# Attention and routed low-rank layer on one core: the output bias, the split of the third stage's weights and the last vector work put elsewhere

## The chip, the core and the metric

One of the eight cores of a Trainium2 chip runs the whole kernel. The metric is the device time of one execution in microseconds (us), and of several executions the median counts. The core's engines run side by side, each through its own list of instructions in order: TensorE (PE in the profile), with its weight loads listed apart (PEld), VectorE (DVE), ScalarE (ACT), GpSimd (POOL) and SyncE (SP), which here only issues DMAs. They wait for each other through semaphores: an instruction raises one when it is done, and another engine's list holds a wait for a value of it.

## The reference

```
x: (4, 1024, 256)
h  = layernorm(x)                          # no scale, no offset
qkv = h @ W_attn                           # 16 query heads of 16, 4 key heads of 16, 4 value heads of 64
q, k = rope(q), rope(k)
probs = softmax(q k^T / 4)                 # 4 query heads share one key and value head, no mask
x  = x + (probs @ v) @ W_out + b_out
h  = layernorm(x)
gates = softmax(h @ W_router + b_router)   # 6 experts, the two largest gates are kept
x  = x + h @ W_base + b_base + (h @ A_s) @ B_s + sum_e gate_e * (h @ A_r[e]) @ B_r[e]
```

The result must be right to float32 accuracy. So most products are made in three passes, with each operand split into a high half (rounded to the type that TensorE multiplies at full rate) and a low half (the rest).

## The kernel before

Rows of x are held as 32 tiles of 128 rows in `xs`. There are three stages.

The first stage projects the tiles and stores rotated queries and keys to DRAM. It is not touched.

The second stage is attention. It runs over 64 **blocks** (`pb`, 0 to 63), each one pair of heads by 512 queries, and a block has 8 **units** (`kt`, 0 to 7), one for each 128 keys. The unit number over the whole stage is `n = 8 pb + kt`, up to `UNITS - 1 = 511`. In a unit:

- TensorE makes the scores of the first pass for a later unit (L1240), which VectorE reduces to a row maximum (`row_max`, L790) and for every second of which ScalarE sums exponentials (`sum_exp`, L977); then the scores of the second pass for the next unit (L1259), from which ScalarE makes `probs` (L1031); and the product of `probs` with the values (L1272). The first pass runs `LEAD = 14` units ahead, so its last scores come at `n = UNITS - 15`, in the second unit of block 62.
- GpSimd adds up the probabilities of half of the queries (`add_keys`, L620 and L623) in each unit but `kt = 0`. ScalarE may not overwrite a buffer of `probs` before these sums have read it (a ring of 4).
- Once a block: in unit 3 GpSimd makes the next block's shift (`new_shift`, L599), ScalarE rounds it (`high_shift`, L994), GpSimd makes its rest (`low_shift`, L606). In units 5 and 6 the block before is divided by its sums (`invert` on ScalarE, L1002 and L1004; `divide` on GpSimd, L630) and split (`high_context` on ScalarE, L1017; `low_context` on GpSimd, L637). At the end of unit 7 VectorE copies the product out of PSUM (`keep_context`, L806).
- From block 5 on TensorE also multiplies by the output weights in units 0 and 4 (`project`, L1296), and VectorE adds the result to `xs` (`add_output`, L812). Blocks 0 to 4 have no such work. A tile must have its output bias added before (`b_biased`); GpSimd does that, two tiles an instruction, in units 3 and 7 of blocks 0 to 3 (L712), two instructions each time.

The third stage normalises the tiles again and runs the router and the low-rank paths in 16 sets of two tiles (`step`). Its weights `wf` are split into `wf_h` by ScalarE (L1144) and `wf_l` by GpSimd (L718) in block 62. The first two sets' activations are transposed and split (`set_copy` on ScalarE, L384, `set_low` on VectorE, L391) before the second stage ends. Then TensorE finishes the last quarter of the output projection (60 products of L1296), VectorE adds it, takes statistics of the last four tiles (`tile_statistics`, L348, `tile_moments`, L354, of which GpSimd makes `rstd` in `set_rstd`) and the steps follow. In a step VectorE adds the router's bias (`lg`, L740), takes the maximum (L744), ScalarE takes the exponentials (L952), VectorE makes gates and weighted paths (L756 to L780) and the low half of a later set (L391), which TensorE's next transposes (L400) wait for.

The order of all of it is written out by hand in one loop for each engine; each loop tests `kt` and `n`.

## Time and profile before

| | us |
|---|---|
| median of 3 runs | 1186.1 (1185.36 to 1188.09) |
| the profiled execution | 1184.33 |
| its span on the core | 1182.5 |
| TensorE busy | 1148.3 (97%) |
| ScalarE busy | 994.2 (84%) |
| VectorE busy | 849.1 (72%) |
| GpSimd busy | 820.0 (69%) |

The span is what the instructions of the core fill; the execution's own time has 1.8 us around it. Times in the trace count from the start of the span. The first stage ends near 98 us, block 0 runs until 114 us, block 5 begins near 180 us, block 62 near 1077 us and the last steps near 1119 us. A row of the timeline shows what came just before an instruction in brackets: how long its engine sat idle, and who released it. Busy shares are means over stages which differ, so they don't tell what bounds one of them.

### The profile page before, as it was taken

The page shows a single profiled execution, that of the slowest core. Times are in us where ns is not written, and L with a number is a line of the kernel's source. Part 1 is how long each engine was busy: PE and PEld are TensorE (multiplying, and loading weights), DVE is VectorE, ACT ScalarE, POOL GpSimd, SP SyncE. Part 2 cuts the span into 40 slices and gives each one's busy share as a digit, 9 for nine tenths or more (in the row PEclk, how much of TensorE's full clock was granted, in tenths as well). Part 3 has the DMA queues.
Part 4 walks back from the last instruction along what each step waited for, and adds up shares of the span by engine and source line. Part 5 has one row for each costly group of instructions (what it writes and reads, how often), then busy time and mean ns, then how long its engine had stood idle before and what let it go on. Part 6 is the DMA issues. An engine that isn't in the chain of part 4 may idle for free.

```text
span 1182.5 us, 19650 instructions
## 1 busy us (share of the span) xinstructions
PE 1148.3 (97%) x5956; PEld 502.7 (43%) x5956; DVE 849.1 (72%) x1193; ACT 994.2 (84%) x2106; POOL 820.0 (69%) x861
## 2 busy tenths in 40 slices
PE   7898899999999999999999999999999999999998
PEld 6873223333333333333333333333333333333687
DVE  6896667777777777777777777777777777774387
ACT  4567888998999888999989889989998899898564
POOL 6865997677777777677776776777777777778500
PEclk9998999999999999999999999999999999999999
DMA  9934101111111111111111111111111111100012
GB/s 293 290 122 133 48 26 38 42 42 43 42 43 39 34 42 42 42 42 43 39 34 36 37 40 42 42 43 43 42 34 39 42 42 42 43 2 3 1 63 81
DMA packets 57594, 66.19 MB, mean 56 GB/s; under 512 B 24481, under 2 KB 34962, under 8 KB 57490
## 3 DMA queue, kind: packets, MB, share of 16 engines
q1 hardware_dynamic: 56798, 63.75, 18.6%
q8 instruction: 49, 0.80, 0.3%
q10 hardware_dynamic: 692, 1.18, 0.3%
q14 instruction: 55, 0.45, 0.1%
HBM read 49.17 MB, written 15.73 MB: 55 GB/s over the span
## 4 chain that ended last, share of the span: by engine, by line
PE 86%; DVE 4%; POOL 4%; issue 2%; DMA 2%; ACT 1%; SPq 1%; POOLq 0%; ACTq 0%; DVEq 0%
PE ps L1272 40%; PE ps L1240 17%; PE ps L1259 10%; PE ps L1296 10%; PE ps L1287 3%; PE ps L1183 2%; POOL key_sums L623 2%; PE ps L1337 2%; DMA qk_parts<-late 1%; POOL xs L712 1%; DVE negm L790 1%; PE ps L1207 1%; PE ps L400 1%; DVE late L884 1%; DVE rope_s L865 1%
## 5 line engine op out<-in xcount | busy, mean ns | idle before, releaser
L790 DVE TENSOR_REDUCE negm<-ps 128x1 f32<-128x1024 f32 x512 | 625.8, 1223 | 269.1 <-PE ps L1240 266.0
L1031 ACT ACTIVATE probs<-ps 128x512 f32<-128x512 f32 x1024 | 557.9, 603 | 70.4 <-PE ps L1259 70.0
L623 POOL TENSOR_TENSOR key_sums<-key_sums,probs 128x512 f32<-128x512 f32 x384 | 490.6, 1278 | 173.2 <-ACT probs L1031 162.9
L1272 PE MATMUL ps<-probs,values 128*64 128x512 f32 x2048 | 550.0, 615 | 0.2 <-DVE ctx_even L806 0.2
L977 ACT ACTIVATE ps<-ps,negm 128x1024 f32<-128x1024 f32 x256 | 279.6, 1092 | 3.2 <-DVE negm L790 2.7
L1240 PEld LDWEIGHTS ps<-k,q 48*128 48x128 f32 x1024 | 95.9, 184 | 415.7 <-issue 201.0
L1240 PE MATMUL ps<-k,q 48*128 48x512 f32 x1024 | 256.6, 498 | 7.7 <-ACT ps L977 3.6
L1259 PE MATMUL ps<-q,k 50*128 50x512 f32 x1024 | 212.6, 411 | 4.0 <-ACT probs L1031 3.9
L1272 PEld LDWEIGHTS ps<-probs,values 128*64 128x64 f32 x2048 | 107.0, 135 | 157.8 <-ACT probs L1031 93.2
L620 POOL TENSOR_TENSOR key_sums<-probs 128x512 f32<-128x512 f32 x64 | 81.8, 1278 | 69.8 <-ACT probs L1031 69.8
L1296 PE MATMUL ps<-wo_h,late 128*128 128x256 f32 x512 | 122.1, 304 | 1.0 <-DVE q L391 1.0
L1259 PEld LDWEIGHTS ps<-q,k 50*128 50x128 f32 x1024 | 97.2, 186 | 30.5 <-ACT probs L1031 16.4
L1296 PEld LDWEIGHTS ps<-wo_h,late 128*128 128x128 f32 x512 | 86.6, 188 | 29.6 <-issue 28.2
L1296 PE MATMUL ps<-wo_l,late 128*128 128x256 f32 x256 | 71.9, 281 | 0.0
L812 DVE TENSOR_TENSOR xs<-xs,ps 128x256 f32<-128x256 f32 x123 | 51.0, 416 | 7.7 <-PE ps L1296 7.7
L977 ACT ACTIVATION_READ_ACCUMULATOR ps<-ps,negm 128x1 f32 x256 | 52.9, 207 | 0.0
L1296 PEld LDWEIGHTS ps<-wo_l,late 128*128 128x128 f32 x256 | 48.4, 189 | 0.0
L1337 PE MATMUL ps<-wa_h,q 128*128 128x256 f32 (+1 forms) x128 | 42.2, 330 | 3.2 <-DVE wa_l L851 2.3
L1002 ACT ACTIVATE rope_c<-ps 128x256 f32<-128x256 f32 x64 | 24.6, 384 | 22.4 <-PE ps L1287 22.4
L1076 ACT ACTIVATE values<-ps,pair_rstd 128x256 f32<-128x256 f32 x32 | 15.2, 474 | 32.3 <-PE ps L1337 30.2
L1287 PE MATMUL ps<-key_sums,ones 128*64 128x256 f32 x256 | 41.7, 404 | 0.0
L637 POOL TENSOR_TENSOR late<-qkr,late 128x512 fp32r<-128x512 f32 x32 | 41.0, 1282 | 0.7 <-ACT late L1017 0.7
(94 smaller groups left out, 957.7 us busy)
## 6 DMA issues: line engine op xcount, KB each, us to landing
q<-qk_parts SPq DMA_DIRECT2D x384, 64.0 KB, 2.6
qk_parts<-late SPq DMA_DIRECT2D x16, 512.0 KB, 4.0
k<-qk_parts SPq DMA_DIRECT2D x62, 128.0 KB
out_dram<-values SPq DMA_DIRECT2D x16, 256.0 KB, 2.1
k<-qk_parts SPq DMA_DIRECT2D x62, 64.0 KB
xs<-in_L_attn_x_dram SPq DMA_DIRECT2D x7, 512.0 KB, 6.4
probs<-in_x_dims_dram SPq DMA_DIRECT2D x5, 512.0 KB, 4.4
qk_parts<-late SPq DMA_DIRECT2D x16, 128.0 KB, 4.3
```

The costliest lines, as they stand in the source:

```text
L620: nc.gpsimd.tensor_tensor(total, last, new, ALU.add).then_inc(b_sum, 1)
L623: nc.gpsimd.tensor_tensor(total, total, new, ALU.add).then_inc(b_sum, 1)
L790: nc.vector.tensor_reduce(negm[:, pb % 4, j % TPB:j % TPB + 1], ps[:, bank:bank + 2, :], AX.XY, ALU.max, negate=True).then_inc(b_max, 1)
L812: nc.vector.tensor_tensor(xs[:, tile, :], xs[:, tile, :], ps[:, bank, 0:D], ALU.add).then_inc(b_added, 1)
L977: nc.scalar.activation(tile, tile, ACT.Exp, bias=negm[:, pb % 4, col], accum_out=den[:, pb % 4, col]).then_inc(b_exp1, 1)
L1031: nc.scalar.activation(probs[:, n % RING, h, :], ps[:, bank_scores(n, h), :], ACT.Exp).then_inc(b_exp2, 1)
L1240: mm = nc.tensor.matmul(ps[:, bank + k, :], q3[pb % QRING][rows, h, qt * P:(qt + 1) * P], k3[pb // 2 % KRING][rows, k * HT:(k + 1) * HT], ...
L1259: nc.tensor.matmul(ps[:, bank_scores(n, h), :], k3[pb // 2 % KRING][rows, kt * P:(kt + 1) * P], q3[pb % QRING][rows, h, :], start=True, st ...
L1272: mm = nc.tensor.matmul(ps[h * DV:(h + 1) * DV, bank_ctx, :], values[:, rows, g * DV:(g + 1) * DV], probs[:, n % RING, h, :], start=(kt == ...
L1287: mm = nc.tensor.matmul(ps[h * DV:(h + 1) * DV, bank_sums(pb), 0:HT // 2], ones[:, 0:DV], key_sums[:, pb % 2, h, :], start=True, stop=True)
L1296: mm = nc.tensor.matmul(ps[:, bank, 0:D], c[:, slot, cols], w[:, pairs[part], :], start=first and i == 0, stop=last and i == 2)
L1337: mm = nc.tensor.matmul(ps[:, bank, 0:hi - lo], a, w[:, c, lo:hi], start=(c == 0 and j == 0), stop=(c == DC - 1 and j == 2))
```

## The change

Four things are put elsewhere. No arithmetic is added or taken away.

- The bias add of `xs` (16 instructions of GpSimd, two tiles each) leaves units 3 and 7 of blocks 0 to 3 and goes to unit 0 of blocks 1 to 16, one a block. GpSimd's wait for the weights' transfers goes from ahead of the stage to ahead of the first of them.
- `wf_h` on ScalarE goes from unit `UNITS - 15` (unit 1 of block 62) to `UNITS - 12` (unit 4), and `wf_l` on GpSimd from `UNITS - 14` (unit 2 of block 62) to `UNITS - 8` (unit 0 of block 63).
- On VectorE the low half of set 1 (`set_low(dve, 1, 1)`) comes ahead of the last block's `keep_context` instead of behind it.
- `stats` has four slots instead of two. The statistics of the last four tiles are taken one behind the other, and their moments come in step 1, behind that step's maximum. Semaphore values follow.

```diff
-        stats = sb("stats", [P, 2, 6])
+        stats = sb("stats", [P, QUAD, 6])
...
-            if t >= 2:
-                dve.wait_ge(c_norm, 2 * (t - 1))
-            nc.vector.bn_stats(stats[:, t % 2, :], xs[:, t, :]).then_inc(c_norm, 1)
+            if t >= QUAD:
+                dve.wait_ge(c_norm, 2 * (t - QUAD + 1))
+            nc.vector.bn_stats(stats[:, t % QUAD, :], xs[:, t, :]).then_inc(c_norm, 1)
...
-            dve.wait_ge(c_norm, 2 * t + 1)
+            dve.wait_ge(c_norm, 2 * t + 1 if t < TILES - QUAD else 2 * TILES - QUAD)
...
-            pool.wait_ge(c_norm, 2 * FSET * (k + 1))
+            last_tile = FSET * (k + 1) - 1
+            pool.wait_ge(c_norm, 2 * (last_tile + 1) if last_tile < TILES - QUAD else TILES + last_tile + 1)
...
-                pool.wait_ge(weights_in, 16 * nweights)
                 for n in range(UNITS):
...
-                    if kt in (3, 7) and n < TPB * QUAD:
-                        for t in range(4 * (n // 4), 4 * (n // 4) + 4, 2):
-                            rows = xs[:, t:t + 2, :]
-                            nc.gpsimd.tensor_tensor(rows, rows, bo_row[:, :].unsqueeze(1).to_broadcast([P, 2, D]),
-                                                    ALU.add).then_inc(b_biased, 1)
+                    if kt == 0 and 0 < pb <= TILES // 2:
+                        if pb == 1:
+                            pool.wait_ge(weights_in, 16 * nweights)
+                        rows = xs[:, 2 * pb - 2:2 * pb, :]
+                        nc.gpsimd.tensor_tensor(rows, rows, bo_row[:, :].unsqueeze(1).to_broadcast([P, 2, D]),
+                                                ALU.add).then_inc(b_biased, 1)
...
-                    if n == UNITS - 14:
+                    if n == UNITS - 8:
                         pool.wait_ge(c_wf_high, 1)
...
+                    if k == 1:
+                        for t in range(TILES - QUAD, TILES):
+                            tile_moments(dve, t)
...
+                    if n == UNITS - 1:
+                        set_low(dve, 1, 1)
                     if kt == TPB - 1:
                         keep_context(pb)
...
-                    if n in (UNITS - 5, UNITS - 1):
-                        k = (n - UNITS + 5) // 4
-                        set_low(dve, k, k)
+                    if n == UNITS - 5:
+                        set_low(dve, 0, 0)
...
                 for t in range(TILES - QUAD, TILES):
                     tile_statistics(dve, t)
-                    tile_moments(dve, t)
...
-                    if n == UNITS - 15:
+                    if n == UNITS - 12:
                         act.wait_ge(weights_in, 16 * nweights)
                         nc.scalar.copy(wf_h, wf[:, :, :]).then_inc(c_wf_high, 1)
```

GpSimd's list, from the end of block 0 into block 1, before (L712 is the bias, L620 and L623 the sums of `probs`, L599 and L606 the shift):

```order
L712 TENSOR_TENSOR xs<-xs,bo_row 128x512 x2
L620 TENSOR_TENSOR key_sums<-probs 128x512
L623 TENSOR_TENSOR key_sums<-key_sums,probs 128x512
L599 TENSOR_TENSOR shift<-negm,lnden 128x8
L606 TENSOR_TENSOR shift_parts<-shift,shift_parts 128x2x4
L623 TENSOR_TENSOR key_sums<-key_sums,probs 128x512
L712 TENSOR_TENSOR xs<-xs,bo_row 128x512 x2
L623 TENSOR_TENSOR key_sums<-key_sums,probs 128x512 x2
L630 TENSOR_TENSOR ctx_even<-ctx_even,rope_c 128x2x128
```

and the same stretch in the changed kernel, where the bias is L716, the sums L623 and L626, the shift L602 and L609:

```order
L716 TENSOR_TENSOR xs<-xs,bo_row 128x512
L623 TENSOR_TENSOR key_sums<-probs 128x512
L626 TENSOR_TENSOR key_sums<-key_sums,probs 128x512
L602 TENSOR_TENSOR shift<-negm,lnden 128x8
L609 TENSOR_TENSOR shift_parts<-shift,shift_parts 128x2x4
L626 TENSOR_TENSOR key_sums<-key_sums,probs 128x512 x3
L633 TENSOR_TENSOR ctx_even<-ctx_even,rope_c 128x2x128
```

Of four bias instructions a block one is left, ahead of the block's first sum.

GpSimd's list in block 62, from its unit 1, before (L718 is `wf_l`; `wf`, `wf_h` and `wf_l` lie in `wf`, `k_2` and `q_4`):

```order
L620 TENSOR_TENSOR key_sums<-probs 128x512
L623 TENSOR_TENSOR key_sums<-key_sums,probs 128x512
L718 TENSOR_TENSOR q_4<-wf,k_2 128x748
L599 TENSOR_TENSOR shift<-negm,lnden 128x8
L606 TENSOR_TENSOR shift_parts<-shift,shift_parts 128x2x4
L623 TENSOR_TENSOR key_sums<-key_sums,probs 128x512 x3
```

and in the changed kernel from unit 2 of block 62 into block 63:

```order
L626 TENSOR_TENSOR key_sums<-key_sums,probs 128x512
L602 TENSOR_TENSOR shift<-negm,lnden 128x8
L609 TENSOR_TENSOR shift_parts<-shift,shift_parts 128x2x4
L626 TENSOR_TENSOR key_sums<-key_sums,probs 128x512 x3
L633 TENSOR_TENSOR qkr<-qkr,rope_c 128x2x128
L626 TENSOR_TENSOR key_sums<-key_sums,probs 128x512
L640 TENSOR_TENSOR late<-qkr,late 128x512
L626 TENSOR_TENSOR key_sums<-key_sums,probs 128x512
L722 TENSOR_TENSOR q_4<-wf,k_2 128x748
L623 TENSOR_TENSOR key_sums<-probs 128x512
```

The split no longer stands ahead of the shift of block 63 but behind the last sum of block 62.

VectorE's list at the end of the second stage, from the last block's copy to step 1, before:

```order
L806 COPY qkr<-ps 128x512
L391 TENSOR_TENSOR q_1<-ps,q_0 128x512
L740 TENSOR_TENSOR lg<-ps,br_row 128x12
L744 TENSOR_REDUCE nmax<-lg 128x2
...
L812 TENSOR_TENSOR xs<-xs,ps 128x256 x4
L348 BN_STATS stats<-xs 128x6
L354 BN_AGGR moments<-stats 128x2
L348 BN_STATS stats<-xs 128x6
L354 BN_AGGR moments<-stats 128x2
...
L740 TENSOR_TENSOR lg<-ps,br_row 128x12
L744 TENSOR_REDUCE nmax<-lg 128x2
L756 RECIPROCAL linv<-lsum 128x2
```

and in the changed kernel (each line number is a few higher):

```order
L394 TENSOR_TENSOR q_1<-ps,q_0 128x512
L813 COPY qkr<-ps 128x512
L744 TENSOR_TENSOR lg<-ps,br_row 128x12
L748 TENSOR_REDUCE nmax<-lg 128x2
...
L819 TENSOR_TENSOR xs<-xs,ps 128x256 x4
L348 BN_STATS stats<-xs 128x6 x4
L744 TENSOR_TENSOR lg<-ps,br_row 128x12
L748 TENSOR_REDUCE nmax<-lg 128x2
L355 BN_AGGR moments<-stats 128x2 x4
L763 RECIPROCAL linv<-lsum 128x2
```

The low half of set 1 and the copy have changed places, and the four moments stand behind step 1's maximum.

## Rows read from the trace of the kernel before

**Rows 1.** Busy time by stretch; columns are PE, PEld, DVE, ACT, POOL:
```profile
114.76:131.60 16.84, 14.74 (x68) 4.61 (x68) 10.59 (x11) 14.03 (x29) 16.25 (x16) 1.00 0.26 72
...
148.20:164.66 16.46, 14.97 (x70) 4.62 (x68) 10.46 (x11) 14.08 (x30) 15.87 (x16) 1.00 0.12 35
164.66:180.07 15.41, 14.71 (x70) 4.55 (x68) 10.51 (x12) 14.20 (x30) 13.48 (x14) 1.00 0.14 38
...
195.95:211.70 15.75, 15.75 (x81) 5.96 (x82) 11.26 (x14) 14.23 (x29) 11.14 (x12) 1.00 0.16 42
```

**Rows 2.** Chain that ended last, blocks 1 to 4 (114 to 180 us), by line:
```profile
by line: POOL key_sums L623 38.1%; POOL xs L712 21.0%; issue 16.5%; POOL key_sums L620 7.6%; PE ps L1272 4.7%; PE ps L1240 3.5%; PE ps L1259 2.5%; ACT ps L977 1.8%; ACT probs L1031 1.0%; POOL shift L599 1.0%; POOL shift_parts L606 0.9%; ACT
```

**Rows 3.** Timeline, GpSimd at the end of block 3: start, duration, engine, line, operation, tiles:
```profile
164.83 2.50 POOL L712 TENSOR_TENSOR xs<-xs,bo_row 128x512 f32<-128x512 f32 x2
```

**Rows 4.** Timeline, ScalarE in blocks 3 and 4, idle time and releaser in brackets:
```profile
153.66 0.20 ACT L994 CAST shift_parts<-shift 128x8 fp32r<-128x8 f32 x1 [0.63 <-POOL shift L599]
...
161.19 0.62 ACT L1017 CAST late<-ctx_even 128x512 fp32r<-128x512 f32 x1 [1.19 <-POOL ctx_even L630]
...
170.18 0.20 ACT L994 CAST shift_parts<-shift 128x8 fp32r<-128x8 f32 x1 [0.64 <-POOL shift L599]
```

**Rows 5.** Timeline, VectorE, the copies that end blocks 0 and 4:
```profile
114.07 0.69 DVE L806 COPY ctx_even<-ps 128x512 f32<-128x512 f32 x1
...
179.38 0.69 DVE L806 COPY ctx_even<-ps 128x512 f32<-128x512 f32 x1
```

**Rows 6.** Timeline, GpSimd from the end of block 4 into block 5:
```profile
179.08 1.27 POOL L623 TENSOR_TENSOR key_sums<-key_sums,probs 128x512 f32<-128x512 f32 x1
181.43 1.27 POOL L620 TENSOR_TENSOR key_sums<-probs 128x512 f32<-128x512 f32 x1 [1.08 <-ACT probs L1031]
184.01 1.28 POOL L623 TENSOR_TENSOR key_sums<-key_sums,probs 128x512 f32<-128x512 f32 x1 [1.32 <-ACT probs L1031]
```

**Rows 7.** Timeline of all engines in block 62:
```profile
1079.24 0.80 ACT L1144 CAST k<-wf 128x748 fp32r<-128x748 f32 x1
...
1081.11 1.27 POOL L623 TENSOR_TENSOR key_sums<-key_sums,probs 128x512 f32<-128x512 f32 x1 [1.61 <-ACT probs L1031]
...
1082.34 1.76 POOL L718 TENSOR_TENSOR q<-wf,k 128x748 fp32r<-128x748 f32 x1
...
1084.30 0.20 ACT L994 CAST shift_parts<-shift 128x8 fp32r<-128x8 f32 x1 [2.00 <-POOL shift L599]
...
1085.05 0.49 PE L1259 MATMUL ps<-q,k 50*128 50x512 f32 x2 [1.45 <-ACT probs L1031]
```

**Rows 8.** Timeline, ScalarE in block 62, unit 5:
```profile
1087.08 0.38 ACT L1002 ACTIVATE rope_c<-ps 128x256 f32<-128x256 f32 x1 [0.34 <-PE ps L1287]
```

**Rows 9.** Timeline, GpSimd in block 63, units 1 and 2:
```profile
1094.19 1.27 POOL L620 TENSOR_TENSOR key_sums<-probs 128x512 f32<-128x512 f32 x1 [0.50 <-ACT probs L1031]
1097.12 1.28 POOL L623 TENSOR_TENSOR key_sums<-key_sums,probs 128x512 f32<-128x512 f32 x1 [1.66 <-ACT probs L1031]
```

**Rows 10.** Timeline, TensorE, the last sums of keys and the next projection:
```profile
1109.06 0.60 PE L1287 MATMUL ps<-key_sums,ones 128*64 128x256 f32 x4
1110.62 0.39 PE L1296 MATMUL ps<-wo_h,late 128*128 128x256 f32 x1 [0.96 <-DVE q L391]
```

**Rows 11.** Timeline, VectorE, from the last block's copy to step 1:
```profile
1109.88 0.68 DVE L391 TENSOR_TENSOR q<-ps,q 128x512 fp32r<-128x512 f32 x1
...
1119.00 0.43 DVE L348 BATCH_NORM_STATS2 stats<-xs 128x6 f32<-128x256 f32 x1
...
1121.81 0.18 DVE L354 BATCH_NORM_AGGREGATE moments<-stats 128x2 f32<-128x6 f32 x1
1121.90 0.14 DVE L740 TENSOR_TENSOR lg<-ps,br_row 128x12 f32<-128x12 f32 x1
```

**Rows 12.** Timeline, TensorE: last product of step 1's set, transposes of set 4:
```profile
1120.35 0.33 PE L1183 MATMUL ps<-k,q 128*128 128x374 f32 x1
...
1125.90 0.63 PE L400 MATMUL ps<-id,xhat 128*128 128x128 f32 x4 [0.94 <-DVE q L391]
```

## What the change should do to the time

> **What bounds the kernel now.** I read the page's busy shares first, which name TensorE, and then asked for each stretch that the change touches which engine its chain of waits runs over, since a mean of 97% hides three places.
>
> The first is blocks 1 to 3. By stretch, GpSimd is busy 16.25 us of block 1's 16.84 us and 15.87 of block 3's 16.46, while TensorE has only 14.7 to 15.0 us of work; in the later block from 195.95 to 211.70 TensorE is busy all 15.75 us and GpSimd 11.14 [rows 1]. The chain of waits from 114 to 180 us says the same: the sums of `probs` (L623, L620) and the bias (L712) of GpSimd are two thirds of it [rows 2]. So these blocks go at GpSimd's pace, though they have no output projection and should be the shortest of all. ScalarE shows how the delay is passed on: in block 3 it waits 0.63 us for the shift and 1.19 us for the divided context, in block 4, where GpSimd still has a pair of biases from block 3 to work off, 0.64 us for the shift [rows 3, 4].
>
> The second is block 62. `wf_l` stands on GpSimd between the second sum and the shift of block 63; ScalarE waits 2.00 us for that shift, and TensorE 1.45 us for ScalarE [rows 7].
>
> The third is the end of the second stage. TensorE waits 0.96 us for the low half of set 1 [rows 10], which VectorE makes behind the last block's copy [rows 11], and 0.94 us in front of the transposes of set 4, for VectorE's chain in step 1 [rows 12].
>
> From block 5 to 61 TensorE is the bound at about 15.7 us a block, and in the steps of the third stage the work repeats evenly. The change leaves both as they are, so what is won ahead of them or between them should reach the end whole.
>
> **Part 1, the bias.** Blocks 1 to 4 take from the copy at 114.07 to the copy at 179.38 [rows 5], which is 65.31 us. The bias costs GpSimd 2.50 us a pair, so 1.25 each [rows 3]; of four in a block one is left. GpSimd's demand falls from 16.25 to 16.25 - 3 x 1.25 = 12.5 us [rows 1], under ScalarE's 14.0 to 14.2 and TensorE's 14.7 [rows 1]. GpSimd is no bound then, and what is late next is ScalarE and TensorE passing work to and fro. How long such a block is, no stretch of the trace shows undisturbed, so I bound it. From above: block 4's 15.41 us, with a GpSimd that is late for half of it. From below: block 3 less its two waits, 16.46 - 0.63 - 1.19 = 14.64, and block 4 less its one, 15.41 - 0.64 = 14.77 [rows 1, 4]; ScalarE's busy 14.2 lies lower still. The one bias left comes ahead of the first sum of the block and can push the shift by about 0.2 us in units with so short a period, so I take 14.9 us, near the two corrected blocks. Four of them are 59.6 us: **5.7 us less**, with bounds of 65.31 - 4 x 15.41 = 3.7 and 65.31 - 4 x 14.64 = 6.8. Block 0 keeps its length: from 109 us on TensorE's units there follow each other without a gap that GpSimd made.
>
> In blocks 5 to 16 twelve biases are new. There GpSimd ends a block's last sum at 179.08 + 1.27 = 180.35, then idles 1.08 us before the first sum of the next block and 1.32 us before the second, both times for `probs` [rows 6]. An add of 1.27 us moves the first sum by 0.2 us, and the second, which comes right ahead of the shift, not at all. I cost them at nothing; without that cover each would cost up to 1.27 us. Who waits behind: `add_output` for `b_biased`, but tile 0 is first asked for in block 5 and biased in block 1, and the need for tiles grows slower (four in eight blocks) than the supply (two a block). The wait for the weights' transfers, moved from 97 us to unit 0 of block 1, was over long before in either place: nothing.
>
> **Part 2, the split of the weights.** Without the ScalarE copy in unit 1, the `probs` of unit 2 start once their scores are there, some 0.3 us earlier (the copy is 0.80 long, part of it in a wait that was there anyway), and so does GpSimd's sum at 1081.11. Without L718, the shift follows that sum directly: 1.73 us are gone from the list (1082.34 to 1084.07, the shift's start). Together the shift comes 0.3 + 1.7 = **2.0 us** earlier, which is also the whole wait of ScalarE [rows 7]. ScalarE then goes straight on from the `probs` of unit 3, and TensorE's scores at 1085.05 come 2.0 us earlier, of which 1.45 were its idle time and the rest slack in the units before. Bounds: 1.45, if only TensorE's wait is counted, and 2.1.
>
> Where the two go: the copy lands between the `probs` of units 4 and 5, in a time where TensorE projects and sums the keys; behind the `probs` of unit 5 ScalarE still waits 0.34 us for L1287 [rows 8], and a little ahead of them for their scores. So 0.80 us find some 0.5 us of idle time, and what is left over, up to 0.3, goes into the slack of TensorE's longest unit: I take 0. The GpSimd half lands ahead of block 63's first sum, where 0.50 and 1.66 us are idle before the first two sums, 2.16 together against 1.76 [rows 7, 9]: the first is moved, the second not. In block 63 there is no shift to delay. The user of `wf_l` comes in the last unit, ten us later. Nothing.
>
> **Part 3, the low half of set 1.** It waits for ScalarE's copy near 1105.7, when VectorE has nothing to do until 1109.27. Put first it is done long before the last copy, which it doesn't delay. TensorE's projection can follow L1287, whose four go out 0.12 us apart from 1109.06: it starts near 1109.54 instead of 1110.62 [rows 10], **1.1 us** earlier. The next wait in that list is for the last `low_context`, asked for some 6 us further on (the last twelve of 60 products), where it has 2 us to spare. Bounds 0.8 and 1.1.
>
> **Part 4, statistics and moments.** Before, four pairs stand between the last `add_output` and step 1's `lg`: from 1119.00 to 1121.90, 2.90 us [rows 11]. Now four statistics, at most 4 x 0.43 = 1.72, so `lg` could start at 1120.72. Its input is there when TensorE's last product of the set ends, 1120.35 + 0.33 = 1120.68 [rows 12]. So `lg` starts near 1120.75, 1.15 us earlier. The moments, 4 x 0.18 = 0.72, go into the time in which VectorE waits for ScalarE's exponentials (0.74 us in the same step), so the chain behind is earlier by the same. It ends at the transposes of set 4, which come 1.15 us earlier: 0.94 of it is TensorE's wait there [rows 12], the rest a wait for ScalarE just before. GpSimd's `rstd` for the last four tiles comes some 0.7 us later, against a use ten steps on: nothing. I take **1.1 us**, with bounds of 0.5 and 1.2.
>
> Here a rule speaks for less. The eight instructions last 4 x 0.43 + 4 x 0.18 = 2.44 us of 2.90, so 0.46 us lies between them [rows 11]. The Trainium skill, page "VectorE: DVE Perf Modes", section "The DRAIN you can't avoid", says that the pipe is emptied behind every operation and that chaining without semaphores saves nothing, so one should reduce the number of operations and not the waits. By it the 0.46 would stay, only the 0.72 of moments would go, and the whole sum would be 9.5 instead of 9.9.
>
> **Sum.** 5.7 + 2.0 + 1.1 + 1.1 = 9.9 us. The profiled execution took 1184.33 (span 1182.5 and 1.8 around it), so it would take 1174.4. It lies 1.8 us under the median of the runs, 1186.1, which is what I start from: 1186.1 - 9.9 = **1176.2**.
>
> **Rivals.** *Blocks 1 to 4 keep block 4's pace.* If the 0.64 us that ScalarE waits there is filled by another wait of the loop between TensorE and ScalarE, they take 15.41 us each and part 1 gives 3.7: 1178.2. For it: TensorE idles 0.7 us in block 4, and not all of it is named as GpSimd's. Against: block 3 less its waits is as short as block 4 less its own.
>
> *Blocks 1 to 4 go down to ScalarE's work.* At 14.2 us each part 1 gives 65.31 - 56.8 = 8.5 and the time is 1173.4. Against: ScalarE also has waits of 0.2 us for the second-pass scores, several a block, which don't depend on GpSimd.
>
> *The gains at the end are taken back.* If another input of the projection or of `lg` is late (the low context of block 62, the adds of the last tiles), parts 3 and 4 give nothing: 1186.1 - 7.7 = 1178.4. Against: each such input is ready 1 us or more ahead in the timeline.
>
> *Slower.* The new biases in blocks 5 to 16 push GpSimd's shift, ScalarE waits for it, and TensorE, which has no idle time there, for ScalarE. At the full 1.27 us it is 12 x 1.27 = 15.2 us against the gain of 9.9: 1191.4. It ends slower once a block loses over 9.9 / 12 = 0.8 us. Against it stand the 2.40 us of idle time for 1.27 of work [rows 6], and that ScalarE has 1.5 us a block to spare there (14.23 of 15.75 [rows 1]).
>
> *It doesn't do what it says.* GpSimd is late in blocks 1 to 4 for its own sums alone and the bias is only what shows: then nothing but 4.2 us of the other parts comes, or still less, and a result within 0.2% is possible, near 1184. Against: GpSimd's work without the bias is 11.1 us in every later block [rows 1].
>
> **How the numbers follow.** Chances: forecast 0.56 (1176.2, itself 1174.5 to 1177.7), block 4's pace 0.18, ScalarE's work as the bound 0.10, no gain at the end 0.10, little or nothing 0.03, slower 0.03. The range of 8 in 10 must take in the bounds of part 1 with the two rivals at 1178.2 and 1178.4 and their own spread of some 1.5 us; below, 1173.4 lies at its rim: 1173.2 to 1180.2. A change of under 0.2%, 2.4 us, can't be told from none here. Faster 0.94, same 0.03, slower 0.03.
>
> **What would show it.** Right: blocks 1 to 4 of 14.6 to 15.2 us with GpSimd under 13 us busy in each, no wait of ScalarE for the shift over 0.3 us there; blocks 5 to 16 still 15.7 us, the bias in them starting at the end of the block's last sum; block 62 near 14.2 us, with no 2 us wait; the projection right behind L1287; `lg` of step 1 about 1.8 us behind the start of the statistics and TensorE waiting under 0.6 us at the transposes of set 4. Wrong: blocks 5 to 16 longer than 15.9, blocks 1 to 4 over 15.4, or a new wait of TensorE for `wf_l` in the last unit.

## The result, and the profile after the change

| | before | after |
|---|---|---|
| median of the runs, us | 1186.53 (1185.36 to 1188.09, 4 runs) | 1176.43 (1175.59 to 1176.76, 4 runs) |
| profiled execution, us | 1184.33 | 1176.64 |
| its span, us | 1182.5 | 1174.8 |

The ratio on record is 0.9912 with a 95% interval of 0.9901 to 0.9924. By the medians the kernel is 10.1 us faster, at 1176.43 where 1176.2 was forecast. On the page of the changed kernel these are the busy times and, from the chain that ended last, the shares by engine:

```profile
PE 1148.3 (98%) x5956; PEld 502.8 (43%) x5956; DVE 850.2 (72%) x1193; ACT 994.7 (85%) x2106; POOL 821.5 (70%) x861
...
PE 92%; DVE 4%; DMA 2%; issue 1%; ACT 1%; SPq 1%; POOL 0%; ACTq 0%; DVEq 0%
```

GpSimd has left the chain altogether. These shares don't say where the 10 us went, so I cut every trace at the same marks: the start of VectorE's copy (`keep_context`) that ends each block, the start of the last `lg` (L740 before, L744 after), and the end of the span. A stage is the time between two marks. This is the measure of everything below, in us:

| kernel | blocks 1 to 4 | 5 to 16 | 17 to 61 | 62 | 63 | last copy to last `lg` | last `lg` to end |
|---|---|---|---|---|---|---|---|
| before | 65.31 | 188.85 | 708.06 | 16.24 | 16.74 | 64.53 | 8.70 |
| after | 59.15 | 189.17 | 709.47 | 14.55 | 16.75 | 62.40 | 8.69 |
| difference | -6.16 | +0.32 | +1.41 | -1.69 | +0.01 | -2.13 | -0.01 |

The three places that the prediction named gave 6.16 + 1.69 + 2.13 = 9.98 us. Blocks 5 to 61 took back 1.73 us in this execution; whether the change does that is a question for the runs. The stretch up to the end of block 0, ahead of the first column, took 114.07 us before and 114.62 after (112.47 to 115.44 in all the profiles), another 0.55. So the two profiled spans differ by 9.98 - 1.73 - 0.55 = 7.7 us only, and a single pair of spans is no measure of this change.

**Blocks 1 to 4** are 14.78, 14.79, 14.78 and 14.80 us long, all alike (before: 16.85, 16.55, 16.50, 15.41). The busy times, with the columns of [rows 1], of block 2, of a block behind the first four, and of block 62:

```profile
129.40:144.20 14.80, 14.55 (x70) 4.55 (x70) 10.53 (x11) 14.05 (x30) 12.34 (x13) 1.00 0.15 39
189.70:205.40 15.70, 15.70 (x82) 5.89 (x82) 11.21 (x13) 14.20 (x31) 12.30 (x13) 1.00 0.17 43
1072.40:1086.96 14.56, 14.46 (x70) 5.21 (x70) 4.01 (x7) 13.38 (x28) 10.90 (x12) 1.00 0.01 3
```

GpSimd is down from 16.25 to 12.3 us, TensorE is busy 14.55 of 14.80: no other engine comes as near to filling the block. GpSimd's timeline in unit 0 of block 2 and of block 6, the answer to [rows 3, 6]:

```profile
130.32 1.27 POOL L716 TENSOR_TENSOR xs<-xs,bo_row 128x512 f32<-128x512 f32 x1
131.55 1.27 POOL L623 TENSOR_TENSOR key_sums<-probs 128x512 f32<-128x512 f32 x1
133.52 1.28 POOL L626 TENSOR_TENSOR key_sums<-key_sums,probs 128x512 f32<-128x512 f32 x1 [0.70 <-ACT probs L1038]
134.75 0.20 POOL L602 TENSOR_TENSOR shift<-negm,lnden 128x8 f32<-128x8 f32 x1
...
190.44 1.29 POOL L716 TENSOR_TENSOR xs<-xs,bo_row 128x512 f32<-128x512 f32 x1
191.67 1.28 POOL L623 TENSOR_TENSOR key_sums<-probs 128x512 f32<-128x512 f32 x1
194.13 1.27 POOL L626 TENSOR_TENSOR key_sums<-key_sums,probs 128x512 f32<-128x512 f32 x1 [1.18 <-ACT probs L1038]
```

In the short block as in the long one GpSimd still waits for `probs` ahead of the second sum (0.70 and 1.18 us), which stands right before the shift. The bias fills idle time and pushes nothing.

**Block 62**, ScalarE and then TensorE, the answer to [rows 7]:

```profile
1077.22 1.09 ACT L1038 ACTIVATE probs<-ps 128x512 f32<-128x512 f32 x2 [0.26 <-PE ps L1266]
1078.42 0.20 ACT L1001 CAST shift_parts<-shift 128x8 fp32r<-128x8 f32 x1
1078.65 1.09 ACT L1038 ACTIVATE probs<-ps 128x512 f32<-128x512 f32 x2
1079.62 0.82 ACT L1151 CAST k<-wf 128x748 fp32r<-128x748 f32 x1
1080.33 1.10 ACT L1038 ACTIVATE probs<-ps 128x512 f32<-128x512 f32 x2
...
1076.61 0.50 PE L1266 MATMUL ps<-q,k 50*128 50x512 f32 x2
1078.04 0.50 PE L1266 MATMUL ps<-q,k 50*128 50x512 f32 x2
1079.48 0.49 PE L1266 MATMUL ps<-q,k 50*128 50x512 f32 x2
```

The 2.00 us wait for the shift and the 1.45 us wait of TensorE are gone. Counted from the copy at 1072.41 us that opens the block, `high_shift` comes at 6.01 us; before it came at 8.01. So the shift is 2.0 us earlier, as worked out, and the block only 1.7 us shorter. The whole of block 62 in the kernel before, for comparison with the last row of busy times above:

```profile
1076.29:1092.53 16.24, 14.62 (x70) 5.19 (x70) 4.00 (x6) 13.24 (x28) 12.58 (x13) 1.00 0.01 3
```

**The end of the second stage**, VectorE, TensorE and GpSimd, the answer to [rows 10 to 12]:

```profile
1100.19 0.69 DVE L394 TENSOR_TENSOR q<-ps,q 128x512 fp32r<-128x512 f32 x1 [4.23 <-ACT q L387]
...
1103.49 0.60 PE L1294 MATMUL ps<-key_sums,ones 128*64 128x256 f32 x4
1103.71 0.69 DVE L813 COPY qkr<-ps 128x512 f32<-128x512 f32 x1 [2.83 <-PE ps L1279]
1104.03 0.38 PE L1303 MATMUL ps<-wo_h,late 128*128 128x256 f32 x1
...
1112.40 1.41 DVE L348 BATCH_NORM_STATS2 stats<-xs 128x6 f32<-128x256 f32 x4
...
1114.12 0.17 DVE L744 TENSOR_TENSOR lg<-ps,br_row 128x12 f32<-128x12 f32 x1 [0.31 <-PE ps L1190]
...
1114.44 0.32 DVE L355 BATCH_NORM_AGGREGATE moments<-stats 128x2 f32<-128x6 f32 x2
1115.08 0.32 DVE L355 BATCH_NORM_AGGREGATE moments<-stats 128x2 f32<-128x6 f32 x2 [0.31 <-DVE moments L355]
...
1118.17 0.63 PE L403 MATMUL ps<-id,xhat 128*128 128x128 f32 x4 [0.52 <-DVE q L394]
```

The low half is made 3.5 us ahead of the last copy. The projection follows L1294 without a wait, 0.32 us behind the start of that copy (before: 1.35, 1110.62 against 1109.27). The four statistics take 1.41 us together, and `lg` starts 1.72 us behind the first of them (before: 2.90), held 0.31 us by TensorE, no more by the moments. TensorE's wait at set 4 is 0.52 us, before 0.94.

### The profile page after: what moved, and what is told of

Its sections match the earlier page's. It is cut to its first block, busy times and chain, and to the rows that moved or that the text cites. A ratio compares the mean times of both kernels' runs of the same rounds, so it can differ in the third digit from the quotient of the medians.

```text
span 1174.8 us, 19647 instructions
## 1 busy us (share of the span) xinstructions
PE 1148.3 (98%) x5956; PEld 502.8 (43%) x5956; DVE 850.2 (72%) x1193; ACT 994.7 (85%) x2106; POOL 821.5 (70%) x861
## 3 DMA queue, kind: packets, MB, share of 16 engines
q10 hardware_dynamic: 692, 1.18, 0.3%
## 4 chain that ended last, share of the span: by engine, by line
PE 92%; DVE 4%; DMA 2%; issue 1%; ACT 1%; SPq 1%; POOL 0%; ACTq 0%; DVEq 0%
PE ps L1279 43%; PE ps L1247 18%; PE ps L1266 11%; PE ps L1303 10%; PE ps L1294 3%; PE ps L1190 3%; PE ps L1344 2%; DMA qk_parts<-late 1%; DVE negm L797 1%; PE ps L1214 1%; PE ps L403 1%; DVE late L891 1%; DVE rope_s L872 1%; DVE rope_c L872 1%; ACT probs L1038 0%
## 5 line engine op out<-in xcount | busy, mean ns | idle before, releaser
L626 POOL TENSOR_TENSOR key_sums<-key_sums,probs 128x512 f32<-128x512 f32 x384 | 491.7, 1280 | 178.2 <-ACT probs L1038 167.4
L623 POOL TENSOR_TENSOR key_sums<-probs 128x512 f32<-128x512 f32 x64 | 81.8, 1279 | 57.6 <-ACT probs L1038 57.6
L1266 PEld LDWEIGHTS ps<-q,k 50*128 50x128 f32 x1024 | 97.3, 186 | 25.6 <-ACT probs L1038 12.3
L1294 PE MATMUL ps<-key_sums,ones 128*64 128x256 f32 x256 | 41.7, 404 | 0.0
L640 POOL TENSOR_TENSOR late<-qkr,late 128x512 fp32r<-128x512 f32 x32 | 41.0, 1280 | 0.7 <-ACT late L1024 0.7
```

The source lines that it names most:

```text
L623: nc.gpsimd.tensor_tensor(total, last, new, ALU.add).then_inc(b_sum, 1)
L626: nc.gpsimd.tensor_tensor(total, total, new, ALU.add).then_inc(b_sum, 1)
L1266: nc.tensor.matmul(ps[:, bank_scores(n, h), :], k3[pb // 2 % KRING][rows, kt * P:(kt + 1) * P], q3[pb % QRING][rows, h, :], start=True, st ...
L1294: mm = nc.tensor.matmul(ps[h * DV:(h + 1) * DV, bank_sums(pb), 0:HT // 2], ones[:, 0:DV], key_sums[:, pb % 2, h, :], start=True, stop=True)
```

## The experiments

In each diff "-" is the kernel that the run starts from. First each part alone, put into the kernel before.

**The bias alone:**

```
-                    if kt in (3, 7) and n < TPB * QUAD:
-                        for t in range(4 * (n // 4), 4 * (n // 4) + 4, 2):
-                            rows = xs[:, t:t + 2, :]
...
+                    if kt == 0 and 0 < pb <= TILES // 2:
...
+                        rows = xs[:, 2 * pb - 2:2 * pb, :]
```

> The kernel before with the bias move alone (one add in unit 0 of blocks 1 to 16). Theory: blocks 1 to 4 go from 65.3 us to 59.2 (14.8 each, as in the changed kernel) and all else stays: 6.1 us less, 1180.3 against 1186.5. Rival, GpSimd's new adds cost a little in each later block, since blocks 5 to 61 together took 898.6 us in the changed kernel's profile and 896.9 in that of before: then blocks 5 to 61 are 1.7 us longer here too and the gain is 4.4, 1182.1.

**The split alone** (both halves, at `UNITS - 12` and `UNITS - 8`):

```
-                    if n == UNITS - 14:
+                    if n == UNITS - 8:
...
-                    if n == UNITS - 15:
+                    if n == UNITS - 12:
```

> The kernel before with the split of the third stage's weights moved alone. Theory: block 62 goes from 16.24 us to 14.55, as in the changed kernel, and the time falls by 1.7 us to 1184.8, blocks 1 to 4 stay at 65.3 and blocks 5 to 61 at 896.9. Rival (the full price of the prediction, 2.0 us): 14.2 us for block 62. If blocks 5 to 61 take 898.6 us here, where no bias add lies in them that was not there before, their 1.7 us in the changed kernel's profile have nothing to do with the bias.

**The low half alone:**

```
+                    if n == UNITS - 1:
+                        set_low(dve, 1, 1)
                     if kt == TPB - 1:
                         keep_context(pb)
...
-                    if n in (UNITS - 5, UNITS - 1):
+                    if n == UNITS - 5:
```

> The kernel before with the low half of set 1 put ahead of the last copy, alone. Theory: TensorE's projection starts 0.3 us behind that copy's start instead of 1.35 us, the stretch from the copy to the end falls from 73.2 to 72.2 us: 1.0 us less, 1185.5. Rival, the gain is eaten by the chain of statistics behind it, which is not changed here: 73.2 us and 1186.5.

**The statistics alone** (four slots, and the moments of the last four tiles in step 1):

```
+                    if k == 1:
+                        for t in range(TILES - QUAD, TILES):
+                            tile_moments(dve, t)
...
                     tile_statistics(dve, t)
-                    tile_moments(dve, t)
```

> The kernel before with the last four statistics in a row and their moments in step 1, alone. Theory: the router's bias add of step 1 starts 1.7 us behind the start of the statistics instead of 2.9, held by TensorE's products, and the stretch from the last copy to the end falls by 1.1 us to 72.1: 1185.4. Rival, by the rule that each VectorE operation empties the pipe and waits cost nothing extra: only the 0.72 us of the moments go, 0.7 us less.

The kernel before and the changed one were also profiled again, each beside its experiments, for the scatter of the stages:

> The kernel before, once more. Theory: the 1.7 us by which blocks 5 to 61 differed between the profiles of before and after come and go from execution to execution (708.0 or 709.1 us for blocks 17 to 61 in all kernels so far), as does the length of the first stage (112.5 to 115.4 us to the end of block 0); blocks 1 to 4 take 65.3 us again, block 62 16.24 and the stretch behind the last copy 73.2.

> The changed kernel, once more, in five rounds. Theory: 6.2 us less in blocks 1 to 4, 1.7 in block 62 and 2.1 behind the last copy, 10.0 in all, while blocks 5 to 16 take the 188.9 us of before in an execution whose blocks 17 to 61 take 708.0. Rival, the adds cost something in blocks 5 to 16 by themselves: 189.2 there even when blocks 17 to 61 take 708.0.

Measured, stages in us; the last column is the ratio on record of the run's times to those of the kernel before beside it, with its 95% interval:

| kernel | 1 to 4 | 5 to 16 | 17 to 61 | 62 | copy to last `lg` | `lg` to end | ratio |
|---|---|---|---|---|---|---|---|
| before again | 65.27 | 188.87 | 708.01 | 16.24 | 64.55 | 8.77 | |
| bias alone | 59.08 | 188.86 | 708.35 | 16.24 | 64.54 | 9.71 | 0.9949 [0.9935, 0.9963] |
| split alone | 65.23 | 188.86 | 708.01 | 14.52 | 64.55 | 8.72 | 0.9978 [0.9969, 0.9987] |
| low half alone | 65.30 | 189.08 | 709.09 | 16.26 | 63.47 | 8.72 | 0.9987 [0.9978, 0.9996] |
| statistics alone | 65.25 | 188.84 | 708.01 | 16.30 | 63.41 | 8.69 | 0.9993 [0.9984, 1.0002] |
| after again | 59.07 | 188.87 | 708.32 | 14.52 | 62.41 | 9.24 | 0.9914 [0.9901, 0.9928] |

Each part shortens its own stage: by 6.2, 1.7, 1.06 and 1.12 us, together 10.1 against 10.0 for all at once, so the gains hardly overlap. By the ratios the parts give 0.51, 0.22, 0.13 and 0.07%, together 0.93% against 0.88% or 0.86% for all at once. The interval of the statistics includes 1, so of that part only the stage shows the gain. The plain medians are 1178.67, 1182.66, 1183.86 and 1183.77 us against 1185.31 beside them; their differences add up to 12.3 us, and that is too coarse a measure for parts of 1 to 2 us.

The 1.73 us that blocks 5 to 61 took back in the first profile are not the change's: the changed kernel profiled again has 188.87 and 708.32 there, while the low half alone, which has no new bias, has 189.08 and 709.09. Block by block such a longer execution differs from a shorter one by -0.07 to +0.10 us, most blocks upward. What sets this is open.

A smaller loss does go with the moved bias. In blocks 17 to 61 the bias alone, the changed kernel profiled again and two of the runs below (two instructions a block, moments back) take 708.32 to 708.35 us, where the shorter executions without the new adds take 708.01. It is the same three blocks each time: 21 and 22 take 0.05 to 0.09 us more and 46 takes 0.20 more. No add stands in any of them, and why they are longer is not shown. Counted up to the last `lg`, the changed kernel profiled again is thus 9.7 us shorter than the kernel before profiled again.

**No bias at all.** From the changed kernel; it leaves out all sixteen bias adds, and the wait for them. It asks whether the one add left in a block costs anything.

```
-                    if kt == 0 and 0 < pb <= TILES // 2:
...
-                    dve.wait_ge(b_biased, tile // 2 + 1)
```

> The changed kernel with no output bias added at all, and no wait for it (the sixteen adds are left out). Theory: one add a block is hidden everywhere: blocks 1 to 4 take 59.1 us as with it, blocks 5 to 16 188.9 to 189.2, and the time is that of the changed kernel, 1176.4. Rival: the one add left pushes the shift by 0.2 us in blocks 1 to 4 (as the prediction had it) and by a little in blocks 5 to 16: 58.3 us and 188.5 us here, 1.2 us less in all.

Measured 1176.17 us (ratio 0.9913 [0.9897, 0.9930]): blocks 1 to 4 59.10 against 59.15 and 59.07 with the bias, blocks 5 to 16 188.85 against 188.87. The sixteen adds, 20 us of GpSimd's time, cost nothing in the blocks that they stand in, short or long. Blocks 17 to 61 take 708.01 us here, so the 0.3 us of above go with the adds in their new place (this run leaves out VectorE's wait for them, too). That the remaining bias lengthens the short blocks is refuted. What makes up the 0.25 us between TensorE's 14.55 and the block's 14.80 stays open.

**Two instructions a block instead of one**, in unit 0 of blocks 1 to 8. The place is the same, the fill is double: 2.5 us, where one instruction of 1.27 us left 0.70 us idle, so for 1.97 us of idle time in all.

```
-                    if kt == 0 and 0 < pb <= TILES // 2:
+                    if kt == 0 and 0 < pb <= TILES // 4:
...
-                        rows = xs[:, 2 * pb - 2:2 * pb, :]
+                        for t in range(4 * pb - 4, 4 * pb, 2):
+                            rows = xs[:, t:t + 2, :]
```

> The changed kernel with two bias adds in unit 0 of blocks 1 to 8 instead of one in blocks 1 to 16. Theory: GpSimd's demand stays under the block's length, but the adds fill all of the idle time before the shift and 0.5 us more, in blocks 1 to 4: the shift and ScalarE's wait for it are 0.4 to 0.5 us late there, blocks 1 to 4 take 60.5 to 61.2 us; in blocks 5 to 8 the idle time is 2.4 us for 2.5, so 188.9 to 189.3 for blocks 5 to 16. Rival, only the demand per block counts (13.7 of 14.8 us): 59.1.

GpSimd and then ScalarE in block 2:

```profile
129.48 2.51 POOL L715 TENSOR_TENSOR xs<-xs,bo_row 128x512 f32<-128x512 f32 x2
131.94 1.28 POOL L623 TENSOR_TENSOR key_sums<-probs 128x512 f32<-128x512 f32 x1
133.37 1.27 POOL L626 TENSOR_TENSOR key_sums<-key_sums,probs 128x512 f32<-128x512 f32 x1
134.59 0.20 POOL L602 TENSOR_TENSOR shift<-negm,lnden 128x8 f32<-128x8 f32 x1
...
134.83 0.20 ACT L1000 CAST shift_parts<-shift 128x8 fp32r<-128x8 f32 x1 [0.82 <-POOL shift L602]
```

Measured 1178.99 us (0.9938 [0.9921, 0.9955]). Now the sums follow the bias with no wait for `probs`, ScalarE waits 0.82 us for the shift, and blocks 2 to 4 take 15.48, 15.45 and 15.47 us, 0.7 more than with one instruction. Block 1, where GpSimd still waits 0.52 us ahead of the second sum, stays at 14.76. The stage is 61.16 us, within the 60.5 to 61.2 expected. Blocks 5 to 8 take 16.01, 15.95, 15.93 and 15.92 us, 0.1 to 0.2 each more than in the changed kernel profiled again, so 189.63 for blocks 5 to 16, above the 188.9 to 189.3 expected. ScalarE has no wait for the shift in them, so what lengthens them is open. In blocks 2 to 4 the cover is real and it ends: one instruction fits, two don't, though GpSimd's 13.6 us of work in such a block would fit into the 14.8 us of before.

**Unit 3 instead of unit 0**, one instruction a block:

```
-                    if kt == 0 and 0 < pb <= TILES // 2:
+                    if kt == 3 and 0 < pb <= TILES // 2:
```

> The changed kernel with its one bias add a block in unit 3 of blocks 1 to 16, behind that unit's sum, instead of unit 0. Theory: it is the number of adds in a block that counted and not the unit; GpSimd has 0.64 us idle behind unit 3's sum and 0.67 before unit 6's, so one add of 1.27 fits: blocks 1 to 4 take 59.1 to 59.6 us, blocks 5 to 16 188.9. Rival, the place counts: the division of the block before comes late in unit 5 and ScalarE waits for it, over 0.5 us a block: 61 us or more for blocks 1 to 4.

Measured 1178.99 us (0.9935 [0.9918, 0.9952]). Blocks 1 to 4 take 59.41, nearly as short; blocks 5 to 16 take 191.57, which nothing in the expectation had. (This was one of the longer executions, with 709.60 us for blocks 17 to 61, so the fair comparison is the 189.17 of the changed kernel's first profile: 2.4 us more.) Blocks 11 and 13 are 16.62 and 16.64 us long, and 12 and 14 16.03, which makes 2.3 of the 2.4. GpSimd in block 11, then ScalarE, then TensorE:

```profile
276.17 1.29 POOL L716 TENSOR_TENSOR xs<-xs,bo_row 128x512 f32<-128x512 f32 x1
277.41 0.20 POOL L372 TENSOR_TENSOR var_eps<-moments,eps_row 128x2 f32<-128x2 f32 x1
277.69 0.71 POOL L374 TENSOR_TENSOR rstd<-var_eps,neg_half 128x2 f32<-128x2 f32 x1
...
278.90 2.71 POOL L626 TENSOR_TENSOR key_sums<-key_sums,probs 128x512 f32<-128x512 f32 x2
281.56 0.73 POOL L633 TENSOR_TENSOR ctx_even<-ctx_even,rope_c 128x256 f32<-128x256 f32 x1
...
282.32 0.62 ACT L1024 CAST late<-ctx_even 128x512 fp32r<-128x512 f32 x1 [1.05 <-POOL ctx_even L633]
...
283.49 0.50 PE L1266 MATMUL ps<-q,k 50*128 50x512 f32 x2 [0.54 <-ACT probs L1038]
```

In these blocks `set_rstd` stands in unit 3 as well, four small instructions over 1.5 us. With the bias ahead of them the two sums and the division (L633) are late, ScalarE waits 1.05 us and TensorE 0.54. The 0.2 to 0.3 us of the blocks behind them, 12 and 14, weren't followed up. My expectation looked at an average block and not at those two.

**GpSimd's half of the split alone**, from the kernel before; ScalarE's copy stays in unit 1:

```
-                    if n == UNITS - 14:
+                    if n == UNITS - 8:
```

> The kernel before with the low half of the split (GpSimd, 1.76 us) moved to block 63 and the high half (ScalarE, 0.80 us) left in unit 1 of block 62. Theory: what TensorE waited for was the shift behind the low half, so most of the 1.7 us comes from it alone: block 62 takes 14.6 to 14.8 us against 16.24 before and 14.52 with both. Rival: the copy on ScalarE costs its 0.3 us in full on top, 14.9 us or more.

Measured 1184.32 us (0.9982 [0.9973, 0.9992]), block 62 14.75 us. So of the 1.7 us in that block 1.49 come from L718 and 0.2 from ScalarE's copy. In block 62:

```profile
1083.77 1.28 POOL L623 TENSOR_TENSOR key_sums<-key_sums,probs 128x512 f32<-128x512 f32 x1 [1.59 <-ACT probs L1031]
1085.01 0.20 POOL L599 TENSOR_TENSOR shift<-negm,lnden 128x8 f32<-128x8 f32 x1
1085.24 0.20 ACT L994 CAST shift_parts<-shift 128x8 fp32r<-128x8 f32 x1 [0.28 <-POOL shift L599]
```

The shift follows its sum directly, and ScalarE's wait is 0.28 instead of 2.00 us.

**Moments back behind the statistics**, from the changed kernel: still four slots, so none of the eight waits for its neighbour, but all ahead of `lg`. It separates the removed order from the moved work, on which the rule in the prediction and the sum disagreed.

```
-                    if k == 1:
-                        for t in range(TILES - QUAD, TILES):
-                            tile_moments(dve, t)
...
                 for t in range(TILES - QUAD, TILES):
                     tile_statistics(dve, t)
+                for t in range(TILES - QUAD, TILES):
+                    tile_moments(dve, t)
```

> The changed kernel with the four moments directly behind the four statistics, ahead of the router's bias add of step 1. Theory: the statistics take 1.41 us in a row and the moments 0.32 + 0.31 + 0.32 = 0.95 as in the changed kernel's trace, so the bias add starts 2.4 us behind the start of the statistics, 0.7 us later than in the changed kernel, and the stretch from the last copy to the end is 71.7 us against 71.1: of the 1.1 us of the part 0.5 are from the pairs taken apart and 0.6 from the moments' place. Rival, the pipe is emptied behind each operation whatever the waits: the eight take 2.9 us as in the pairs, and the stretch is 72.2 us.

```profile
1110.71 1.41 DVE L348 BATCH_NORM_STATS2 stats<-xs 128x6 f32<-128x256 f32 x4
1112.26 0.47 DVE L355 BATCH_NORM_AGGREGATE moments<-stats 128x2 f32<-128x6 f32 x3
1113.04 0.18 DVE L355 BATCH_NORM_AGGREGATE moments<-stats 128x2 f32<-128x6 f32 x1 [0.31 <-DVE moments L355]
1113.14 0.14 DVE L744 TENSOR_TENSOR lg<-ps,br_row 128x12 f32<-128x12 f32 x1
```

`lg` starts 2.43 us behind the first statistics: 2.90 in the kernel before, 1.72 in the changed one. From the last copy to the last `lg` it is 62.99 us against 62.40. So the regrouping gives 2.90 - 2.43 = 0.47 us and the move of the moments 0.59 more, and both reach the end: 64.53 - 1.06 of the low half = 63.47, less 0.48 = 62.99, less 0.59 = 62.40. The medians, 1175.47 us (0.9919 [0.9904, 0.9934]) and 1175.17 for the changed kernel beside it, are too near each other to show it.

## Why the prediction was right

**What bounds the kernel** held: GpSimd in blocks 1 to 4, its `wf_l` in block 62, VectorE at the end. The parts were independent, so their gains could be added.

**Part 1: 6.2 us, not 5.7.** The mechanism was right; the size was off by one term. The step that failed is "the one bias left comes ahead of the first sum of the block and can push the shift by about 0.2 us in units with so short a period". It pushes nothing (the run without bias: 59.10 us), since `probs` are late by 0.70 us even there. Without those 0.2 us on top, the estimate from block 4 less its wait, 14.77 us, is what was measured, 14.79. Blocks 5 to 16 lost nothing: 188.87 with the adds, 188.85 without. The rivals at block 4's pace (15.41) and at ScalarE's work (14.2) are both refuted by the 14.79. That TensorE's work is the bound there now is argued from its 14.55 busy us, and the last 0.25 us stay open. The rival "slower" has a true mechanism. Two instructions a block make the shift late, and unit 3 the division, in blocks 11 and 13; then ScalarE and TensorE wait, at 0.7 and 0.9 us a block. The chosen place only doesn't set it off. The prediction put what else the adds might cost later at nothing; 0.3 us in blocks 21, 22 and 46 go with them, and their cause is open.

**Part 2: 1.7 us, not 2.0.** The shift came 2.0 us earlier, exactly. What failed is "of which 1.45 were its idle time and the rest slack in the units before". The block fell from 16.24 to 14.55 us, and TensorE is busy 14.46 us of the 14.56 in the window, so it has next to nothing more to give. Before, the block had 16.24 - 14.62 = 1.62 us of TensorE's idle time. 1.5 of it went, and TensorE's busy time for the same 70 products fell by 0.2 as well. The price was near that idle time, and not ScalarE's 2.00.

**Part 3: 1.06 us, forecast 1.1.** The projection starts where L1294 lets it. Nothing behind it asked for more: the stage shrank by the same amount.

**Part 4: 1.12 us alone, 1.07 behind the other parts, forecast 1.1.** `lg` at 1.72 us (forecast 1.8) and TensorE's 0.31 us as the new bound, as worked out. The rival by which `lg` or the projection would be held by another input is refuted. So is the smaller sum of 9.5: taking the pairs apart alone gave 0.47 us, where the rule let the 0.46 us between the eight instructions stay. That rule is the sentence of the Trainium skill, page "VectorE: DVE Perf Modes", section "The DRAIN you can't avoid", by which the emptying of the pipe can't be skipped by chaining operations without semaphores. The same section also says that a next operation that is not held starts earlier, which the prediction left out. This is what the trace shows: four statistics take 1.41 us and not 4 x 0.43 = 1.72. For these instructions the measurement decides for the second sentence.

**Sum.** 6.2 + 1.7 + 1.06 + 1.07 = 10.0, against 9.9: the errors of parts 1 and 2, +0.5 and -0.3, nearly cancel, and that is luck. The start, 1186.1, and the median beside the changed kernel, 1186.53, differ by 0.4 us, so that 1176.43 against 1176.2 is nearer than the method deserves.

## What to carry to other kernels

Put extra work on an engine where it already waits for something that comes anyway, right ahead of the step that others wait for, and look at the blocks that have a second rare guest in the same place, not at the average one. When a wait goes, what the stretch gains is nearer to the idle time of the engine that becomes the bound (its span less its busy time in that stretch) than to the length of the wait that was removed: 1.7 us in block 62, for 1.62 of idle time and a wait of 2.00. It is an estimate and no cap. Block 2 had 16.55 - 15.02 = 1.53 us of idle time and gained 1.76, because TensorE's busy time for the same 70 products fell too, from 15.02 to 14.54:

```profile
130.92:147.47 16.55, 15.02 (x70) 4.64 (x70) 10.52 (x11) 14.13 (x30) 15.96 (x16) 1.00 0.16 39
```

When gains are small, cut the trace at a repeated instruction and compare stages: 1.1 us shows there to 0.1 us, and hardly at all in the medians.

## What the runs showed of the hardware

**The clock at the very end.** From the last `lg` to the end the kernels take 8.7 to 8.8 us, but 9.24 in the second profile of the changed kernel, 9.30 in unit 3 and 9.71 with the bias alone. The busy times of the last microseconds, with the granted clock behind GpSimd's column, of the changed kernel's first profile and then of the bias alone:

```profile
1167.80:1170.80 3.00, 1.80 (x8) 1.12 (x9) 2.09 (x8) 0.37 (x1) 0.00 (x0) 1.00 0.24 87
1169.80:1171.80 2.00, 1.30 (x6) 0.68 (x4) 0.86 (x3) 0.37 (x1) 0.00 (x0) 1.00 0.27 95
```

```profile
1169.90:1172.90 3.00, 1.87 (x5) 1.44 (x6) 1.24 (x5) 0.37 (x1) 0.00 (x0) 0.77 0.35 123
1171.90:1173.90 2.00, 1.68 (x4) 0.77 (x3) 0.70 (x2) 0.00 (x0) 0.00 (x0) 0.50 0.37 131
```

In the three us of each first row TensorE is busy 1.80 and 1.87 us and waits in between. In the changed kernel's profile the clock holds 1.00 (2.4 GHz) until the last four products are done, at 1171.56. In the other it is down at 0.50 (1.2 GHz) behind 1171.90, and the same products, which start at 1171.51, take 2.07 us instead of 1.13. TensorE's timeline, first of the changed kernel, then of the bias alone:

```profile
1170.43 1.13 PE L1214 MATMUL ps<-wlr,hw_t 113*128 113x256 f32 x4 [0.46 <-ACT hw_t L972]
```

```profile
1171.51 2.07 PE L1208 MATMUL ps<-wlr,hw_t 113*128 113x256 f32 x4 [0.46 <-ACT hw_t L966]
```

The code of that stretch is the same in all the kernels, and the same changed kernel had it both ways (1.13 us for these products in its first profile, 1.60 in its second), so the change isn't the cause; a comparison of single spans would have charged it 1 us.

**A VectorE operation that lasts as long as GpSimd's.** In step 0 of the changed kernel, GpSimd and VectorE:

```profile
1106.58 1.30 POOL L640 TENSOR_TENSOR late<-qkr,late 128x512 fp32r<-128x512 f32 x1 [0.73 <-ACT late L1024]
...
1106.64 1.32 DVE L772 TENSOR_TENSOR above<-gates 128x72 f32<-128x72 f32 x1
```

L772 compares 72 numbers a row and takes 0.23 us in each of the other 15 steps; here it takes 1.32, and ends 0.08 us behind GpSimd's L640. In the kernel before it was another operation, L758, 0.87 us from 1112.88 to 1113.75, beside an L637 that ended at 1113.72. It fits the Trainium skill, page "SBUF — State Buffer", section "Who interferes with whom", by which a VectorE instruction with two inputs in SBUF contends with a GpSimd instruction that reads SBUF; all of these do. No run here separates it from other causes, and it lies off the path that sets the end.

**A gap between moments.** Of the four moments in a row one starts 0.31 us late in either grouping (above, releaser: the moments before it), though all four wait only for the statistics and none needs another's result. It isn't explained.
